# The second attention's projections from stacked fp16 halves in a whole language-model tower

## The chip, the cores and the metric

The kernel runs on one core of a Trainium2 chip, as one program. The metric is the time of the program on the device in microseconds. The core's engines work beside one another and meet at semaphores: TensorE (PE) for matmuls, VectorE (DVE), ScalarE (ACT) for activations, GpSimd (POOL), and SyncE (SP), which here issues DMAs.

## The reference

A tower for 16 sequences of 1024 tokens, 64 channels: a token convolution over 9 gathered embeddings, a softmax attention with 8 heads, a mixture of experts, a second attention, and a second mixture of experts. Each block adds to the residual h. The change lies in the second attention:

```python
xn = x / maximum(norm(x) * rsqrt(64), EPS) * g        # x is the layernormed h
uv = silu(xn @ W_uv + b_uv)                           # 64 -> 3 * 128
u, v, base = uv[:128], uv[128:256], uv[256:]
q = base * gamma[0] + beta[0]
k = base * gamma[1] + beta[1]
attn = square(relu(q @ k.T * rsqrt(128)))             # 1024 x 1024, no softmax
h = h + (u * (attn @ v)) @ W_o + b_o
```

## The kernel before

The program goes through the blocks one after another, each in its own function and its own hardware block, with a barrier of all engines between. h stays in SBUF as [128 tokens, 128 tiles, 64]. `emit_attention1` does the second attention. Each of its turns (`body(b, par, ...)`) works on batch b and prepares batch b+1, so there is a first turn without a batch of its own, which only prepares batch 0, then turn 0, seven passes of a hardware loop with two turns each, and a last turn that prepares nothing.

A turn has eight steps, m = 0 to 7, one for each tile of 128 keys. The order of every engine is written out by hand, and each engine takes its instructions in that order.

- PE: `scores(m)` makes key tile m against all 1024 queries in PSUM (`sps`, two buffers), with q and k in fp16 high and low parts, three products of each half of 512 queries. Then `attend(m-1)` adds v times the squared scores (`a_sb`) in `ops`, in fp32. Then, for m = 1 to 4, `operand(kind)` makes one of four things for the next batch in the one buffer `pps`: "xT" (eight transposes of the normalised tokens `xn`), "base", "u", and "v". At m = 5 comes `project()`, the output projection of the batch before, again in `pps`. Base and u are computed as weights x tokens, 128 features by 1024 tokens, in two matmuls of 512 columns; v as tokens x weights, in eight matmuls of 128 columns. All are fp32, and the trace shows each fp32 matmul (not the transposes) as two records. The bias is a 65th row: `xT` has a row of ones, `wuv` has the bias as its row 64.
- DVE: at each m a relu with scale, `sps` to `a_sb` (L1460). At m = 0 the gate u x `ops` (L1437), at m = 4 four passes that make q and k and their high parts from `base`, at m = 6 the addition of the projection to h and the mean of h, and at the end of the turn the variance.
- ACT: at each m the square of `a_sb` (L1494), and for m = 1 to 4 the reading of `pps`: a copy to `xT` (L1499), then SiLU to `base` (L1501), u and v (L1504). Each reading gives `p_free`, on which PE's next `operand` waits; it has one credit, so `pps` serves one at a time.
- POOL: for the next batch xn = (h - mean) x r1 x r2, three passes (L1330), and the low parts of q and k (L1337), and h - mean of the finished batch (L1341).

The weights of all blocks are loaded at the start of the kernel: `Weights.start` puts their DMAs on SP's queue (L86) inside the embedding block, in the order of the blocks. PE and DVE wait for them at the start of their block. `scaled` is what PE waits for at the start of the second attention; before, it stands for the row of ones.

The first attention and the first mixture of experts of this kernel already hold activations as a stack of two fp16 halves: x in fp16 in partitions 0 to 63, x minus that in fp16 in partitions 64 to 127, and both halves of the weights' rows alike, so that one matmul over 128 rows forms the product of a weight part with high plus low. Their rows are used below: L705 is v of the first attention, L690 its transposes, L1095 and L1152 the doubling of xn and the low half in the mixture of experts.

## Time and profile before

| | |
|---|---|
| median of 3 runs | 3029.02 us (3028.67 to 3031.84) |
| profiled execution | 3034.8 us, its span 3032.7 us |
| PE busy over the span | 2682.0 us (88%) |
| DVE, ACT, POOL busy | 2104.9, 1960.5, 1164.7 us |
| embedding, 0 to 242 us | PE busy 181.0 us, DMA engines 59% |
| first attention, 242 to 1700 us | PE busy 1350.7 us |
| first mixture of experts, 1700 to 2277 us | PE busy 512.9 us |
| second attention, 2277 to 2830 us | PE 528.9, DVE 291.9, ACT 210.4, POOL 142.2 us busy, granted clock 0.97 |
| of it, 2290 to 2297 us | PE 5.9 of 7 us busy, granted clock 0.50 |
| second mixture of experts and output, 2830 to 3032.7 us | PE busy 108.6 us, clock 0.75 |

A row of a timeline is one instruction, or several alike that follow each other (x4). PE's records overlap: a matmul's duration includes the way through the array, and what it costs in a stream is the distance from its start to the next one's. The bracket at the end of a row is the idle time of the engine just before, and what ended it.

### The profile page before, as it was taken

To read this page: it belongs to the slowest core of one execution; us is meant where nothing else is said; L and a number is where in the kernel's file an instruction comes from. 1 tells how busy PE (TensorE), PEld (TensorE's weight loads), DVE (VectorE), ACT (ScalarE), POOL (GpSimd) and SP (SyncE) were. 2 spreads that over 40 slices of the span, in tenths; PEclk is the share of its full clock that TensorE was granted. 3 is DMA by queue.
4 is the path that set the end of the run, shared out by engine and by line. 5 is a ranking of instruction groups with operands and counts; after the bars stand their busy time and mean duration, and the time that the engine had idled before them with its cause. 6 is when DMAs were issued, how large, how long until landed. Compare 5 with 4: busy or idle time off the path is not lost. (4 is left out here: it accounts for less than half of the span.)

```text
span 3032.7 us, 49380 instructions
## 1 busy us (share of the span) xinstructions
PE 2682.0 (88%) x18838; PEld 1059.0 (35%) x18838; DVE 2104.9 (69%) x2984; ACT 1960.5 (65%) x2875; POOL 1164.7 (38%) x1062
## 2 busy tenths in 40 slices
PE   6883999999999999999999499999988999999375
PEld 3441232322223323222332234444434544544221
DVE  3444989998998898899889745545534555555577
ACT  2332999999999999999999355555553334333153
POOL 5652443333234433333441334444432222221366
PEclk9995999999999999999999699999998999999697
DMA  7651211111111111111111021121110000000011
GB/s 195 179 159 28 50 44 34 48 42 43 33 48 48 35 41 42 48 35 41 48 43 27 1 80 62 57 84 56 58 55 1 0 0 0 0 0 0 9 54 49
DMA packets 86998, 142.41 MB, mean 47 GB/s; under 512 B 28257, under 2 KB 30498, under 8 KB 86946
## 3 DMA queue, kind: packets, MB, share of 16 engines
q1 hardware_dynamic: 75170, 99.74, 12.0%
q0 software_dynamic: 11776, 41.97, 4.7%
q8 instruction: 33, 0.54, 0.1%
q14 instruction: 19, 0.16, 0.0%
HBM read 78.19 MB, written 4.72 MB: 27 GB/s over the span
## 5 line engine op out<-in xcount | busy, mean ns | idle before, releaser
L742 DVE TENSOR_REDUCE nmax<-ring 128x1 f32<-128x1024 f32 x1024 | 1192.0, 1212 | 125.5 <-PE ring L668 122.5
L790 ACT ACTIVATE exps<-ring,nmax 128x1024 f32<-128x1024 f32 x1024 | 1139.9, 1114 | 112.4 <-DVE nmax L742 110.8
L668 PE MATMUL ring<-k_stack,q_stack 96*128 96x512 f16 x2048 | 625.3, 388 | 57.7 <-ACT exps L790 28.2
L682 PE MATMUL outT<-exps,vz 128*32 128x256 f32 x8192 | 640.5, 391 | 0.9 <-DVE gated L754 0.5
L824 POOL TENSOR_TENSOR vz<-v,rz 128x128 f32<-128x128 f32 x257 | 102.5, 399 | 894.2 <-DVE rz L749 830.5
L1074 ACT ACTIVATE hid<-hps,b 128x1024 f32<-128x1024 f32 x256 | 283.2, 1113 | 222.3 <-PE hps L1017 222.2
L682 PEld LDWEIGHTS outT<-exps,vz 128*32 128x32 f32 x8192 | 169.5, 108 | 418.0 <-issue 392.4
L1460 DVE TENSOR_SCALAR a<-sps 128x1024 f32<-128x1024 f32 x128 | 156.2, 1220 | 212.3 <-PE sps L1361 210.4
L1494 ACT ACTIVATE a<-a 128x1024 f32<-128x1024 f32 x128 | 135.3, 1057 | 254.0 <-DVE a L1460 254.0
L668 PEld LDWEIGHTS ring<-k_stack,q_stack 96*128 96x128 f16 x2048 | 123.0, 98 | 469.6 <-ACT exps L790 329.2
L1027 PE MATMUL yps<-hid,w 128*64 128x512 f32 x1024 | 270.2, 606 | 13.0 <-ACT hid L1074 13.0
L1372 PE MATMUL ops<-a,v 128*128 128x512 f32 x512 | 243.6, 598 | 10.4 <-ACT a L1494 9.7
L1123 POOL TENSOR_TENSOR acc<-acc,term 128x512 f32<-128x512 f32 x112 | 142.5, 1272 | 248.9 <-DVE term L1248 248.9
L1017 PE MATMUL hps<-xs,w1h 128*64 128x512 f16 x1024 | 200.2, 383 | 2.7 <-issue 2.7
L1017 PE MATMUL hps<-xs,w1l 128*64 128x512 f16 x1024 | 200.0, 382 | 0.0
L790 ACT ACTIVATION_READ_ACCUMULATOR exps<-ring,nmax 128x1 f32 x1024 | 198.2, 194 | 0.0
L1248 DVE SCALAR_TENSOR_TENSOR term<-yps,b,wb 128x512 f32<-128x512 f32 x112 | 84.0, 750 | 113.3 <-PE yps L1027 112.3
L247 POOL DMA_INDIRECT win<-in_table,idx x128 | 121.6, 950 | 86.7 <-PE psT L265 62.0
L1337 POOL TENSOR_TENSOR a_ql<-a_q,a_qh 128x1024 f16<-128x1024 f32 x16 | 42.0, 2627 | 282.1 <-DVE a_qh L1469 282.1
L265 PE MATMUL psT<-ident,win 128*128 128x128 f32 x640 | 95.7, 293 | 53.7 <-DVE winT L368 27.1
L836 POOL TENSOR_TENSOR split_lo<-split_in,split_hi 128x1024 f16<-128x1024 f32 x64 | 136.4, 2132 | 11.4 <-POOL split_hi L830 11.4
L368 DVE COPY winT<-psT 128x640 f32<-128x640 f32 x64 | 52.7, 823 | 126.3 <-PE psT L265 126.3
(247 smaller groups left out, 3526.4 us busy)
## 6 DMA issues: line engine op xcount, KB each, us to landing
wb<-m_spread SPq DMA_DIRECT2D x256, 128.0 KB, 2.9
q_stack<-split_hi SPq DMA_DIRECT2D x256, 64.0 KB, 2.0
k_stack<-split_hi SPq DMA_DIRECT2D x256, 64.0 KB, 2.0
q_stack<-split_lo SPq DMA_DIRECT2D x128, 64.0 KB, 2.0
k_stack<-split_lo SPq DMA_DIRECT2D x128, 64.0 KB, 2.0
out_h<-h SPq DMA_DIRECT2D x16, 256.0 KB, 2.0
win<-in_table,idx POOLq DMA_INDIRECT x128, 3.9
n_stack<-split_hi SPq DMA_DIRECT2D x16, 128.0 KB, 2.2
```

Source lines behind the costliest of these rows:

```text
L668: last = nc.tensor.matmul(tile[:, j * HALF:(j + 1) * HALF], q_st[e.group][:, e.head, e.tile * P:(e.tile + 1) * P], k_st[e.group][:, e.head ...
L682: last = nc.tensor.matmul(outT[h * DH:(h + 1) * DH, quarter], vz[:, e.n % EG, h * DH:(h + 1) * DH], e_sb[:, e.n % EG, h, quarter], start=f ...
L742: nc.vector.tensor_reduce(nmax[:, e.head:e.head + 1], ring[e.slot][:, :], axis=AX.X, op=ALU.max, negate=True).then_inc(max_done.sem, 1)
L790: nc.scalar.activation(e_sb[:, k, e.head, :], tile[:, :], ACT.Exp, bias=nmax[:, e.head:e.head + 1], scale=1.0, accum_out=zsum[:, k, e.head ...
L836: nc.gpsimd.tensor_tensor(lo[i][:, :], split_in[i][:, :], hi[i][:, :], ALU.subtract).then_inc(split_done.sem, 1)
L1017: last = nc.tensor.matmul(hps[ht % 2][half, cols], w1[:, ht, half], xs[par][:, cols], start=(n == 0), stop=(n == 1), skip_group_check=True)
L1027: last = nc.tensor.matmul(yps[expert % 2][half * D:(half + 1) * D, :], w2_sb[:, ht, :], hid[ht % 2][:, half * HALF:(half + 1) * HALF], sta ...
L1074: nc.scalar.activation(hid[ht % 2][:, :], hps[ht % 2][:, :], ACT.Gelu, bias=b1_sb[:, ht:ht + 1], scale=1.0 / WS).then_inc(gelu_done.sem, 1)
L1123: step(nc.gpsimd.tensor_tensor(acc[:, :], acc[:, :], term[e % 2][:, :], ALU.add))
L1372: last = nc.tensor.matmul(ops_[:, cols], v_sb[par][:, m * P:(m + 1) * P], a_sb[m % 2][:, cols], start=(m == 0), stop=(m == TILES - 1), ski ...
L1460: nc.vector.tensor_scalar(a_sb[m % 2][:, :], sps[m % 2][:, :], 0.0, S1 ** -0.5, ALU.max, ALU.mult).then_inc(relu_done.sem, 1)
L1494: nc.scalar.activation(a_sb[m % 2][:, :], a_sb[m % 2][:, :], ACT.Square).then_inc(a_ready.sem, 1)
```

## The change

In `emit_attention1` the tokens and the weights of the three projections are held in fp16 parts.

- POOL copies the finished xn to a second half of 64 columns, and PE transposes 128 columns of each tile, so that the tokens' channels stand twice, in partitions 0 to 63 and 64 to 127.
- ACT copies all 128 partitions to fp16 (`xs`), and gives `xs_high`. DVE, at m = 1 behind its relu, waits for that and replaces partitions 64 to 127 by the difference between PSUM and the fp16 value. It is now DVE that gives `p_free` for this step.
- The weights, in both halves of the partitions, are multiplied by 64 and split in high and low fp16 (`uvh`, `uvl`) once at the start; `scaled` comes at the end of that. Base and u take two matmuls of each 512 columns, v two for each tile and a third with 33 rows, of which two carry the high and low part of the bias row.
- The biases of base and u become operands of ACT's SiLU, and the factor 1/64 its scale.
- `xn_free` comes with the first matmul of base instead of the last of its first half.
- The weights' DMAs are ten instead of six: wuv twice, two columns and two rows of bias.
- At the end of the embedding block semaphores are set back that were left as they were.

```diff
--- before.py
+++ after.py
@@ -124,7 +124,11 @@
 
 def attention1_weights(ctx, nc, wuv, buv, gam, bet, wo, bo):
     w = Weights(ctx, nc, "a1")
-    w.uv = w.tensor("wuv", [D + 1, 3 * S1], (lambda t: t[0:D, :], wuv), (lambda t: t[D:D + 1, :], buv.unsqueeze(0)))
+    w.uv = w.tensor("wuv", [P, 3 * S1], (lambda t: t[UPPER, :], wuv), (lambda t: t[LOWER, :], wuv))
+    w.bu = w.tensor("buv_u", [P, 1], (whole, buv[0:S1].unsqueeze(1)))
+    w.bb = w.tensor("buv_base", [P, 1], (whole, buv[2 * S1:3 * S1].unsqueeze(1)))
+    v_row = buv[S1:2 * S1].unsqueeze(0)
+    w.bv = w.tensor("buv_v", [33, S1], (lambda t: t[0:1, :], v_row), (lambda t: t[32:33, :], v_row))
 
     w.gb = w.tensor("gb", [P, 4], (lambda t: t[:, 0:2], gam), (lambda t: t[:, 2:4], bet))
     w.wo = w.tensor("wo", [P, D], (whole, wo))
@@ -300,6 +304,8 @@
                 pe.wait_ge(read.sem, read.take())
             convolve(1)
             transpose_back()
+            for q in (cT_ready, out_read):
+                q.settle(pe)
 
         @block.scalar
         def _(act):
@@ -330,6 +336,8 @@
             turns(act, body)
             copy_conv()
             square()
+            for q in (conv_done, centred_done):
+                q.settle(act)
 
         @block.vector
         def _(dve):
@@ -378,6 +386,10 @@
             turns(dve, body)
             take_output(NB - 1)
             measure_variance(NB - 1)
+            for q in (out_done, e_chain, squared):
+                q.settle(dve)
+            dve.drain()
+            dve.sem_inc(out_read.sem, -1)
 
 
 
@@ -1270,8 +1282,12 @@
     with ExitStack() as ctx:
         sb = lambda name, shape, dt=F32: ctx.enter_context(nc.sbuf_tensor(name, shape, dt))
         w_sb, gb, wo_sb, bo_sb = w.uv, w.gb, w.wo, w.bo
-        xn = sb("xn1", [P, TILES, D])
-        xT = sb("xT1", [D + 1, T])
+        xn = sb("xn1", [P, TILES, 2 * D])
+        xs = sb("a1_xs", [P, T], F16)
+        uvh = sb("wuv_h", [P, 3 * S1], F16)
+        uvl = sb("wuv_l", [P, 3 * S1], F16)
+        bv2 = sb("bv_hl", [33, S1], F16)
+        ones = sb("ones1", [33, P], F16)
         base = sb("base", [P, T])
         u_sb, v_sb = ([sb(f"{n}1_{i}", [P, T]) for i in range(2)] for n in "uv")
         full = [sb(f"a1_{n}", [P, T]) for n in "qk"]
@@ -1287,6 +1303,7 @@
 
         s = lambda name, credits=0: Signal(ctx, nc, name, credits)
         scaled = s("scaled1")
+        xs_high = s("xs_high1")
         xn_ready = s("xn_ready1")
         xn_free = s("xn_free1", 1)
         p_done = s("p_done1")
@@ -1324,14 +1341,13 @@
                 if has_next:
                     nxt = 0 if b is None else b + 1
                     pool.wait_ge(xn_free.sem, xn_free.take())
-                    x = xn[:, :, :]
+                    x = xn[:, :, 0:D]
                     for n, (src, stat, op) in enumerate(((batch(h_sb, nxt), mean, ALU.subtract), (x, r1, ALU.mult),
                                                          (x, r2, ALU.mult))):
                         ins = nc.gpsimd.tensor_tensor(x, src, wide(batch(stat, nxt), D), op)
-                        if n < 2:
-                            ins.then_inc(pool_done.sem, 1)
-                            pool.wait_ge(pool_done.sem, pool_done.take())
-                    ins.then_inc(xn_ready.sem, 1)
+                        ins.then_inc(pool_done.sem, 1)
+                        pool.wait_ge(pool_done.sem, pool_done.take())
+                    nc.gpsimd.tensor_copy(xn[:, :, D:2 * D], x).then_inc(xn_ready.sem, 1)
                     for i in range(2):
                         pool.wait_ge(split.sem, split.take())
                         nc.gpsimd.tensor_tensor(low[i][1 - par][:, :], full[i][:, :], high[i][1 - par][:, :],
@@ -1380,18 +1396,22 @@
                 pe.wait_ge(p_free.sem, p_free.take())
                 if kind == "xT":
                     for t in range(TILES):
-                        last = nc.tensor.transpose(pps[0:D, t * P:(t + 1) * P], xn[:, t, :], ident[:, :])
+                        last = nc.tensor.transpose(pps[:, t * P:(t + 1) * P], xn[:, t, :], ident[:, :])
                 elif kind == "v":
                     for t in range(TILES):
-                        last = nc.tensor.matmul(pps[:, t * P:(t + 1) * P], xT[:, t * P:(t + 1) * P],
-                                                w_sb[:, S1:2 * S1], start=True, stop=True)
+                        for n, (left, right) in enumerate(((xs[:, t * P:(t + 1) * P], uvh[:, S1:2 * S1]),
+                                                           (xs[:, t * P:(t + 1) * P], uvl[:, S1:2 * S1]),
+                                                           (ones[:, :], bv2[:, :]))):
+                            last = nc.tensor.matmul(pps[:, t * P:(t + 1) * P], left, right, start=(n == 0),
+                                                    stop=(n == 2))
                 else:
                     col = 0 if kind == "u" else 2 * S1
                     for j in range(2):
-                        last = nc.tensor.matmul(pps[:, j * HALF:(j + 1) * HALF], w_sb[:, col:col + S1],
-                                                xT[:, j * HALF:(j + 1) * HALF], start=True, stop=True)
+                        cols = slice(j * HALF, (j + 1) * HALF)
+                        first = nc.tensor.matmul(pps[:, cols], uvh[:, col:col + S1], xs[:, cols], start=True, stop=False)
+                        last = nc.tensor.matmul(pps[:, cols], uvl[:, col:col + S1], xs[:, cols], start=False, stop=True)
                         if kind == "base" and j == 0:
-                            last.then_inc(xn_free.sem, 1)
+                            first.then_inc(xn_free.sem, 1)
                 last.then_inc(p_done.sem, 1)
 
             def project():
@@ -1425,12 +1445,21 @@
 
         @block.vector
         def _(dve):
-            w.wait(dve)
-            nc.vector.memset(xT[D:D + 1, :], 1.0).then_inc(scaled.sem, 1)
-
             def link(ins):
                 ins.then_inc(chain.sem, 1)
                 dve.wait_ge(chain.sem, chain.take())
+
+            w.wait(dve)
+            nc.vector.memset(ones[:, :], 1.0)
+            nc.vector.memset(bv2[:, :], 0.0)
+            nc.vector.tensor_scalar(w.bv[0:1, :], w.bv[0:1, :], WS, None, ALU.mult)
+            nc.vector.tensor_scalar(w.bv[32:33, :], w.bv[32:33, :], WS, None, ALU.mult)
+            link(nc.vector.tensor_scalar(w_sb[:, :], w_sb[:, :], WS, None, ALU.mult))
+            nc.vector.tensor_copy(bv2[0:1, :], w.bv[0:1, :])
+            nc.vector.tensor_copy(bv2[32:33, :], w.bv[32:33, :])
+            link(nc.vector.tensor_copy(uvh[:, :], w_sb[:, :]))
+            nc.vector.tensor_tensor(bv2[32:33, :], w.bv[32:33, :], bv2[32:33, :], ALU.subtract)
+            nc.vector.tensor_tensor(uvl[:, :], w_sb[:, :], uvh[:, :], ALU.subtract).then_inc(scaled.sem, 1)
 
             def gate_output(par):
                 dve.wait_ge(o_done.sem, o_done.take())
@@ -1461,6 +1490,10 @@
                                                 ALU.mult).then_inc(relu_done.sem, 1)
                     if m == 0 and has_prev:
                         gate_output(1 - par)
+                    if m == 1 and has_next:
+                        dve.wait_ge(xs_high.sem, xs_high.take())
+                        nc.vector.tensor_tensor(xs[LOWER, :], pps[LOWER, :], xs[LOWER, :],
+                                                ALU.subtract).then_inc(p_free.sem, 1)
                     if m == 4 and has_next:
                         dve.wait_ge(base_done.sem, base_done.take())
                         for i in range(2):
@@ -1479,7 +1512,7 @@
                     measure_mean(b)
                     measure_variance(b)
                 if settle:
-                    for q in (squared, chain, o_done, proj_done, s_done, base_done):
+                    for q in (squared, chain, o_done, proj_done, s_done, base_done, xs_high):
                         q.settle(dve)
             turns(dve, body)
 
@@ -1496,13 +1529,17 @@
                     if has_next and 1 <= m <= 4:
                         act.wait_ge(p_done.sem, p_done.take())
                         if m == 1:
-                            nc.scalar.activation(xT[0:D, :], pps[0:D, :], ACT.Copy).then_inc(p_free.sem, 1)
+                            nc.scalar.activation(xs[:, :], pps[:, :], ACT.Copy).then_inc(xs_high.sem, 1)
                         elif m == 2:
-                            nc.scalar.activation(base[:, :], pps[:, :], ACT.Silu).then_inc(p_free.sem, 1)
+                            nc.scalar.activation(base[:, :], pps[:, :], ACT.Silu, bias=w.bb[:, :],
+                                                 scale=1.0 / WS).then_inc(p_free.sem, 1)
                             act.drain().then_inc(base_done.sem, 1)
+                        elif m == 3:
+                            nc.scalar.activation(u_sb[1 - par][:, :], pps[:, :], ACT.Silu, bias=w.bu[:, :],
+                                                 scale=1.0 / WS).then_inc(p_free.sem, 1)
                         else:
-                            nc.scalar.activation((u_sb if m == 3 else v_sb)[1 - par][:, :], pps[:, :],
-                                                 ACT.Silu).then_inc(p_free.sem, 1)
+                            nc.scalar.activation(v_sb[1 - par][:, :], pps[:, :], ACT.Silu,
+                                                 scale=1.0 / WS).then_inc(p_free.sem, 1)
                 for _ in range(has_prev + (b is not None and not has_next)):
                     act.wait_ge(centred_done.sem, centred_done.take())
                     nc.scalar.activation(centred[:, :, :], centred[:, :, :], ACT.Square).then_inc(squared.sem, 1)
```

## Rows read from the trace of the kernel before

**Rows 1.** Busy table: stretch, length, busy us (count) by engine, clock, DMA, GB/s

```profile
2432.00:2800.00 368.00, 360.88 (x1423) 185.46 (x1421) 201.74 (x201) 145.43 (x145) 94.69 (x63) 1.00 0.00 0
```

**Rows 2.** Timeline of PE, one turn: start, us, engine, line, operation, [idle before]

```profile
2500.67 1.04 PE L1383 MATMUL pps<-ident,xn 128*64 128x128 f32 x8
2501.54 0.38 PE L1361 MATMUL sps<-a_qh,a_kh 128*128 128x512 f16 x1
...
2502.84 1.88 PE L1372 MATMUL ops<-a,v 128*128 128x512 f32 x4
2504.56 1.88 PE L1391 MATMUL pps<-xT,wuv 65*128 65x512 f32 x4
2506.28 0.38 PE L1361 MATMUL sps<-a_qh,a_kh 128*128 128x512 f16 x1
...
2509.29 1.88 PE L1391 MATMUL pps<-xT,wuv 65*128 65x512 f32 x4
...
2514.02 1.95 PE L1386 MATMUL pps<-wuv,xT 65*128 65x128 f32 x16
2515.81 0.38 PE L1361 MATMUL sps<-a_qh,a_kh 128*128 128x512 f16 x1
...
2521.85 1.88 PE L1372 MATMUL ops<-a,v 128*128 128x512 f32 x4
...
2532.05 1.95 PE L1372 MATMUL ops<-a,v 128*128 128x512 f32 x4 [0.69 <-ACT a L1494]
2533.84 1.04 PE L1383 MATMUL pps<-ident,xn 128*64 128x128 f32 x8
```

**Rows 3.** One line's instructions, L1152: ns min/median/max, first and last start

```profile
L1152 DVE TENSOR_TENSOR xs<-side,xs x32: 694/694/695, 1734.5 to 2214.2; 64x512 f16<-64x512 f32 x32
```

**Rows 4.** Timeline of ACT, the turn of rows 2

```profile
2501.74 1.02 ACT L1499 ACTIVATE xT<-pps 64x1024 f32<-64x1024 f32 x1 [0.75 <-PE pps L1383]
2504.30 1.06 ACT L1494 ACTIVATE a<-a 128x1024 f32<-128x1024 f32 x1 [1.54 <-DVE a L1460]
...
2519.60 1.06 ACT L1494 ACTIVATE a<-a 128x1024 f32<-128x1024 f32 x1 [2.56 <-DVE a L1460]
```

**Rows 5.** Timeline of DVE, the turn of rows 2

```profile
2503.04 1.22 DVE L1460 TENSOR_SCALAR a<-sps 128x1024 f32<-128x1024 f32 x1 [3.13 <-PE sps L1361]
...
2512.51 1.22 DVE L1460 TENSOR_SCALAR a<-sps 128x1024 f32<-128x1024 f32 x1 [3.51 <-PE sps L1361]
...
2518.35 1.21 DVE L1460 TENSOR_SCALAR a<-sps 128x1024 f32<-128x1024 f32 x1
```

**Rows 6.** Timeline of PE, first attention: first and last fp16 matmul of v

```profile
1630.39 0.23 PE L705 MATMUL ring<-wn_hi,n_stack 128*128 128x128 f16 x1
...
1631.24 0.22 PE L705 MATMUL ring<-wn_lo,n_stack 128*128 128x128 f16 x1
```

**Rows 7.** Timeline of PE, first attention: eight 128-wide transposes, then a score

```profile
332.40 1.07 PE L690 MATMUL ring<-ident,split_in 128*128 128x128 f32 x8
333.44 0.61 PE L668 MATMUL ring<-k_stack,q_stack 96*128 96x512 f16 x2
```

**Rows 8.** Timeline of PE, the stage's first turn, attend(5)

```profile
2324.56 1.99 PE L1372 MATMUL ops<-a,v 128*128 128x512 f32 x4 [0.43 <-ACT a L1494]
```

**Rows 9.** One line's instructions, L1095: POOL copy in the first MoE

```profile
L1095 POOL COPY xn<-xn x16: 607/609/612, 1726.7 to 2208.3; 128x512 f32<-128x512 f32 x16
```

**Rows 10.** Timeline of POOL, the turn of rows 2

```profile
2529.55 1.04 POOL L1330 TENSOR_TENSOR xn<-xn,stats 128x512 f32<-128x512 f32 x1 [0.19 <-POOL xn L1330]
```

**Rows 11.** Timeline of all engines, start of the second attention

```profile
2284.17 3.78 PE L1391 MATMUL pps<-xT,wuv 65*128 65x512 f32 x4 [1.17 <-ACT xT L1499]
...
2293.95 2.12 POOL L1337 TENSOR_TENSOR a_kl<-a_k,a_kh 128x1024 f16<-128x1024 f32 x1 [0.63 <-DVE a_kh L1469]
...
2297.53 0.64 PE L1361 MATMUL sps<-a_qh,a_kh 128*128 128x512 f16 x1
```

**Rows 12.** Timeline of all engines, the kernel's start: SP's queue

```profile
21.46 7.44 SPq L86 DMA_DIRECT2D wuv<-in_a_wuv  x1
```

## The prediction

> **What bounds the kernel now.** I read the table of slices first, to find where the changed code runs: the second attention is the stretch from 2277 to 2830 us of the table above, 18% of the span, and no other stretch computes anything new. Then the busy table of a long inner stretch of it [rows 1]: TensorE (PE) is busy 360.9 of 368 us at a granted clock of 1.00 (its 2.4 GHz level), DVE 202, ACT 145, POOL 95. So this stage is bound by PE, with small gaps. The stage does one batch per turn, and each turn does eight key tiles: scores(m), attend(m-1) and, for m = 1 to 4, one step of the next batch's projections (transposes, base, u, v). The timeline of one turn [rows 2] shows them back to back; a turn is 2533.84 - 2500.67 = 33.17 us. The last column shows where PE does stand still: 0.69 us ahead of attend(0) at 2532.05, waiting for ACT's square. Fifteen turns have such a projection for the next batch; the sixteenth has none, and a short prologue projects batch 0.
>
> **What the change does to PE, per turn.** Prices are distances between starts, since a matmul's own duration overlaps the next.
> Base: one fp32 projection runs from 2504.56 to 2506.28, 1.72 us [rows 2]. It is two matmuls of 512 columns, which appear as four records, 0.43 us each. In fp16 the same 512 columns cost 0.217 us: the six matmuls of scores run from 2501.54 to 2502.84 [rows 2]. New base: 2 halves x 2 = 4 x 0.215 = 0.86. Saved 0.86.
> u: the same instructions, from 2509.29 [rows 2], saved 0.86. The row count of 65 becomes 128, which costs nothing: the 128-row scores already stream at 0.217.
> v: now 2515.81 - 2514.02 = 1.79 us [rows 2]. It becomes 24 fp16 matmuls of 128 columns. The first attention has exactly this form, high and low parts, 128x128: 15 steps from 1630.39 to 1631.24, 0.057 us each [rows 6]. 24 x 0.057 = 1.36. Saved 0.43. A third of the 24 is the bias row (33 rows x 128), a form that isn't in the trace; I bound it by the same 0.057 below and by today's fp32 step of 1.79 / 16 = 0.112 above. With all 24 at 0.112, v costs 2.69, 0.9 more than now. I take 0.057, the row nearest in form.
> Transposes: 64 columns of xn become 128. Now 2501.54 - 2500.67 = 0.87 us [rows 2]; the 128-wide ones of the first attention take 333.44 - 332.40 = 1.04 [rows 7]. Costs 0.17.
> Together 0.86 + 0.86 + 0.43 - 0.17 = 1.98 us less PE work in a turn.
>
> A page weighs against the v term. By rows 6 small matmuls stream at 0.057 us, weight loads hidden. The Trainium skill (TensorE: Matmul & The Clock Gate, Back-to-back issue gap) says that in a real kernel a stream of weight load and matmul at 128 columns settles at about 81 ns each. By that v would be 24 x 81 ns = 1.94 us, an estimate from that page, and would lose 0.15 us instead of saving 0.43. I go by the rows.
>
> **Is PE still what ends last?** I checked each chain that hands PE its input.
> (a) The new DVE subtraction. The copy to fp16 stays on ACT at 1.02 us from 2501.74 [rows 4] (twice the partitions; the 128-row activations beside it take no longer). Then DVE, which would be idle, forms the low half. The first MoE does it on 512 columns in 0.694 us [rows 3]; one of 1024 lies between 1.22 (a DVE pass over 128x1024 of PSUM [rows 5]) and 2 x 0.694 = 1.39. With hand-overs of at most 0.20 us (PE's scores end at 2502.84, DVE starts at 2503.04 [rows 2, 5]), it starts at 2502.96 and ends at 2504.2 or 2504.35. PE wants it at 2504.56 for base. No wait, 0.2 to 0.35 us to spare.
> (b) That subtraction is queued ahead of relu(2), which now starts at 2503.04 [rows 5]; it slips 1.15 us, so ACT's square for it slips from 2504.30 to about 2505.45 and ends at 2506.5 [rows 4]. PE's attend(2) would come at 2506.28 + 1.30 - 0.86 = 2506.7. It holds by 0.2 us, and by nothing at the upper price. This is the tightest place. If it fails, PE waits up to 0.3 us in each turn, 4.5 us in all.
> (c) The end of the v step. DVE does relu(4) at 2512.51, four passes that form q and k, and relu(5) at 2518.35 [rows 5]; ACT squares it until 2519.60 + 1.06 = 2520.66 [rows 4]; PE's attend(5) starts at 2521.85 [rows 2], 1.19 later. The chain starts from scores(4), after base and u but ahead of v, so only v's 0.43 us comes out of the 1.19. It holds. In the first turn there is no output projection between, and PE already waits 0.43 us there [rows 8]: in that turn v's saving is lost, and the turn saves 1.55.
> (d) The stall of 0.69 at attend(0) hangs on the DVE and ACT chain that begins at m = 6, behind all the changed work. It stays as it is.
> (e) POOL's copy of xn to the other half: 0.61 us [rows 9] and one more hand-over of 0.19 [rows 10]. xn was complete at 2530.59 [rows 10], with it at 2531.4; the transposes start at 2533.84 [rows 2]. 2.4 us to spare, so nothing.
> The biases and scales that go into ACT's activations add no instruction.
>
> **Once-only costs.** Prologue: PE now waits for the scaled and split weights before its first transpose. DVE gets three passes over 384 columns and seven small operations; by 1.22 us for 1024 columns [rows 5] some 1.4 us for the three and at most 2 for the rest, about 3.3 in all. Before that point POOL needs about as long for xn, and its copy adds 0.8. So transposes start 0.8 us later (1.3 if DVE ends last). The subtraction and its hand-over add 1.4. Base takes 3.78 us there [rows 11], twice its 1.88 of the inner turns [rows 2] (the granted clock of that stretch is 0.50, the 1.2 GHz level), and loses half, 1.9. Net 0.3 to 0.8 later for q and k, whose last part ends at 2293.95 + 2.12 = 2296.07 [rows 11]. But the first scores start at 2297.53 [rows 11], because PE is still busy with v until then, and u and v become shorter. New start about 2296.9: 0.5 saved (from 1 lost to 1.5 gained).
> Start of the kernel: SP's queue gets four more weight loads, and the one large one takes 7.44 us to issue [rows 12], while the gathers of the embedding share the DMA engines. The added 96 KB is loaded behind the weights needed early. Bounds 0 and 3 us; I take 0.5, since only the sharing of the engines can hurt.
> The semaphore resets at the end of the embedding stand beside a barrier that every engine waits at: 0, at most 0.3.
>
> **Sum.** 14 turns x 1.98 = 27.7; first turn 1.55; prologue 0.5; start -0.5. Total 29.3 us. The profiled execution took 3034.8 us (span 3032.7), so it would be 3005.5. The median of the runs is 5.8 us below it, 3029.0; I give the time against that: 2999.7.
>
> **Rivals.**
> B, small matmuls don't stream or DVE is late. v's 24 steps cost up to 0.112 each, or place (b) fails, or both. For: the 33-row form isn't in the trace, and (b) has 0.2 us to spare. Against: rows 6. v at 0.112: a turn saves 0.65, in all about 10 us, 3019. Only the waits at (b): 29.3 - 4.5 = 24.8, 3004. With v halfway, at 0.084, it costs 2.02 and loses 0.23 where the forecast saves 0.43: 14 x 0.66 = 9.2 less, 20 us saved, 3009. I put B there.
> The rate of the page named above would give 24 x 0.024 = 0.58 us less in a turn than rows 6, so 14 x 0.58 = 8 less and 3008, an estimate from the Trainium skill (TensorE: Matmul & The Clock Gate).
> C, the gain is hidden. PE is relieved, and the chain through DVE, which is queued in order, ends last in each turn; then the saving shrinks to what the gaps left by (b) and (c) allow. For: DVE carries 202 of 368 us and gets 1.2 more in a turn. Against: the spare times above. If relu(2)'s slip ran on through the next two steps, 1 us per turn would be lost: 15 us left, 3014.
> D, slower. The clock of PE falls to its 1.2 GHz level within a turn, since PE now has about as much waiting but less work around it. Price: each microsecond at the lower level loses half of itself, so the saving of 1.98 is gone once 4 us of each turn run at it. If 6 us did, each turn loses 1.0 and the kernel 15 us: 3044. Against: clock 1.00 through the whole inner stretch with its stalls [rows 1], which don't grow.
> E, the change doesn't do what it says: the fp16 pairs would have to cost as much as the fp32 matmul. The scores in the same turn show they don't [rows 2].
>
> **How the numbers follow.** Forecast 0.70, B 0.18, C 0.07, D 0.02, E 0.03. The forecast's own spread is from 2994.5 (transposes free, prologue at its best, no loss at the start: 2.5 + 1.0 + 0.5 more) to 3004 (waits at (b)). To hold 8 in 10 the range takes in most of B: 2994.5 to 3011. Faster by over 0.2% (6.1 us, about what a measurement of this kernel tells from no change): forecast, B, and C, 0.95; within 0.2%: E, 0.03; slower: D, 0.02.
>
> **What would show it.** The turn, between two transposes, at 31.2 us against 33.17. Base and u at 0.86 us, v at 1.36 between starts, transposes at 1.04. The subtraction at 1.2 to 1.4 us, and no idle time of PE ahead of base and attend(2). The stall at attend(0) still 0.7. If v reads above 2 us, or PE waits for ACT or DVE in the m = 2 step, B is right; if the turn is 32 us with PE idle by a microsecond more, C; if the granted clock of the inner stretch is under 1.00, D. An embedding that ends over 1 us later would show that I priced the weight loads too low.

## The result, and the profile after

| | before | after |
|---|---|---|
| median, 7 runs each on the same chip | 3029.02 us (3027.26 to 3032.76) | 3024.12 us (3018.52 to 3025.89) |
| ratio | | 0.9976, 95% interval 0.9965 to 0.9987 |
| profiled execution, its span | 3034.8, 3032.7 us | 3021.7, 3019.9 us |
| second attention | 558.7 us | 552.2 us |
| mean turn of it, inner turns | 33.01 us | 32.65 us |

The change gains 5 us, 0.24%, where 29 were forecast. "Second attention" here and below is the time between the first reciprocal over 128x128 of the layernorm ahead of it and that of the layernorm behind it: 2273.18 to 2831.91 us before, 2266.24 to 2818.47 after. It is 6.5 us shorter. The two profiled executions differ by more, 13 us, because the embedding and the first mixture of experts happened to run 4.1 and 2.5 us faster; more on that below.

The same busy table as [rows 1], of the changed kernel:

```profile
2432.00:2800.00 368.00, 360.33 (x1531) 177.96 (x1530) 217.14 (x211) 146.26 (x145) 100.71 (x73) 1.00 0.00 0
```

PE is as busy as it was, 360 of 368 us, at a full clock. DVE has 15 us more. So PE is still what this stage waits for, and the question is what PE does with its time. Its timeline over one turn, against [rows 2]:

```profile
2522.34 1.96 PE L1388 MATMUL ops<-a,v 128*128 128x512 f32 x4 [0.94 <-ACT a L1527]
2524.13 1.04 PE L1399 MATMUL pps<-ident,xn 128*128 128x128 f32 x8
2525.01 0.38 PE L1377 MATMUL sps<-a_qh,a_kh 128*128 128x512 f16 x1
...
2528.02 0.38 PE L1411 MATMUL pps<-a_xs,wuv_h 128*128 128x512 f16 x1
...
2528.88 0.38 PE L1377 MATMUL sps<-a_qh,a_kh 128*128 128x512 f16 x1
...
2530.18 1.88 PE L1388 MATMUL ops<-a,v 128*128 128x512 f32 x4
2531.89 0.38 PE L1411 MATMUL pps<-a_xs,wuv_h 128*128 128x512 f16 x1
...
2535.77 0.22 PE L1405 MATMUL pps<-wuv_h,a_xs 128*128 128x128 f16 x1
2535.83 0.22 PE L1405 MATMUL pps<-wuv_l,a_xs 128*128 128x128 f16 x1
2535.98 0.23 PE L1405 MATMUL pps<-bv_hl,ones 33*128 33x128 f16 x1
2536.14 0.23 PE L1405 MATMUL pps<-wuv_h,a_xs 128*128 128x128 f16 x1
...
2538.77 0.39 PE L1377 MATMUL sps<-a_qh,a_kh 128*128 128x512 f16 x1
...
2544.82 1.88 PE L1388 MATMUL ops<-a,v 128*128 128x512 f32 x4
...
2554.71 1.95 PE L1388 MATMUL ops<-a,v 128*128 128x512 f32 x4 [0.39 <-ACT a L1527]
2556.50 1.04 PE L1399 MATMUL pps<-ident,xn 128*128 128x128 f32 x8
```

Read from start to start. Base takes 2528.88 - 2528.02 = 0.86 us, and u begins in the same form at 2531.89. The transposes take 2525.01 - 2524.13 = 0.88. But v takes 2538.77 - 2535.77 = 3.00 us, where it took 1.79 in fp32 and 1.36 were forecast. The starts inside it tell where the time goes: 0.06 from the high to the low weights (2535.77, 2535.83), then 0.15 to the bias matmul (2535.98), then 0.16 to the next tile (2536.14). The bias matmul sums over 33 rows of the array, its neighbours over 128. The weight loads (PEld) of the same place:

```profile
2535.77 0.10 PEld L1405 LDWEIGHTS pps<-wuv_l,a_xs 128*128 128x128 f16 x1 [0.33 <-issue]
2535.97 0.09 PEld L1405 LDWEIGHTS pps<-bv_hl,ones 33*128 33x128 f16 x1
2536.13 0.10 PEld L1405 LDWEIGHTS pps<-wuv_h,a_xs 128*128 128x128 f16 x1
2536.15 0.10 PEld L1405 LDWEIGHTS pps<-wuv_l,a_xs 128*128 128x128 f16 x1
```

The load for the bias matmul starts at 2535.97, 0.14 us after the matmul of 2535.83 has begun and 0.01 ahead of its own matmul. The load for the next tile's first waits in the same way until 2536.13. The loads for the low weights (2535.77, 2536.15) are not held: they start with the matmul ahead of their own.

The chain through ACT and DVE that the prediction watched, against [rows 4, 5]:

```profile
2525.21 1.02 ACT L1532 ACTIVATE a_xs<-pps 128x1024 f16<-128x1024 f32 x1 [0.74 <-PE pps L1399]
2528.78 1.06 ACT L1527 ACTIVATE a<-a 128x1024 f32<-128x1024 f32 x1 [2.55 <-DVE a L1489]
```

```profile
2526.26 1.23 DVE L1495 TENSOR_TENSOR a_xs<-pps,a_xs 64x1024 f16<-64x1024 f32 x1 [2.89 <-ACT a_xs L1532]
2527.52 1.23 DVE L1489 TENSOR_SCALAR a<-sps 128x1024 f32<-128x1024 f32 x1
```

ACT copies until 2526.23, DVE subtracts from 2526.26 to 2527.49, and PE starts base at 2528.02 without having waited. Relu(2) then starts at 2527.52, the square at 2528.78, and attend(2) at 2530.18 shows no idle time ahead of it. Counted from the first transpose of the turn, relu(2) starts at 3.39 us, where it started at 2.37: it is 1.0 us later and still covered. Attend(5), at 2544.82, doesn't wait either.

### The profile page after: what moved, and what is told of

It reads as the page before. It is cut to its first block and busy times, and to the rows that moved or that the text cites. A ratio compares the mean times of both kernels' runs of the same rounds, so it can differ in the third digit from the quotient of the medians.

```text
span 3019.9 us, 49699 instructions
## 1 busy us (share of the span) xinstructions
PE 2664.9 (88%) x18966; PEld 1038.7 (34%) x18966; DVE 2131.1 (71%) x3009; ACT 1961.7 (65%) x2875; POOL 1174.4 (39%) x1078
## 5 line engine op out<-in xcount | busy, mean ns | idle before, releaser
L1388 PE MATMUL ops<-a,v 128*128 128x512 f32 x512 | 243.4, 598 | 11.8 <-ACT a L1527 11.1
```

Source lines behind the costliest of these rows:

```text
L1388: last = nc.tensor.matmul(ops_[:, cols], v_sb[par][:, m * P:(m + 1) * P], a_sb[m % 2][:, cols], start=(m == 0), stop=(m == TILES - 1), ski ...
```

## The experiments

Theory T: the row count of v's bias matmul costs the gain. A change of the row count from one matmul to the next makes the weight load wait, 16 times in each v. Rival R1: the third matmul of a tile is slow by itself. Rival R2: DVE's queue took over as the bound. All kernels start from the changed one; e4, e5, e6 and e8 have e1's edit too. Their medians were taken against the kernel before, on one chip for the first four (3034.66 us there) and on another for the last four (3030.90).

| kernel | v's step | inner turns (alternating) | second attention | median us | ratio to before (95%) |
|---|---|---|---|---|---|
| before | 1.79 | 32.86, 33.17 | 558.7 | 3029.02 | |
| after | 3.00 | 32.37, 32.92 | 552.2 | 3024.12 | 0.9976 (0.9965 to 0.9987) |
| e1_bias128 | 1.34 | 30.69, 31.25 | 528.0 | 3002.15 | 0.9890 (0.9873 to 0.9906) |
| e3_bias_first | 1.46 | 30.91, 31.46 | 531.4 | 3003.48 | 0.9895 (0.9878 to 0.9911) |
| e2_no_bias | 0.90 | 30.25, 30.81 | 521.8 | 2997.21 | 0.9873 (0.9857 to 0.9890) |
| e6_no_sub | 1.35 | 30.69, 31.26 | 527.0 | 2998.65 | 0.9880 (0.9864 to 0.9897) |
| e4_bias97 | 1.37 | 30.73, 31.28 | 528.5 | 3001.52, one run | |
| e5_bias64 | 3.00 | 32.37, 32.92 | 552.2 | 3024.82, one run | |
| e7_snake | 2.17 | 31.53, 32.08 | 539.7 | 3008.08, one run | |
| e8_late_wait | as e1 | 30.69, 31.25 | 525.3 | 2999.78 | 0.9898 (0.9882 to 0.9915) |

### e1_bias128: the bias matmul with 128 rows

```diff
-        bv2 = sb("bv_hl", [33, S1], F16)
-        ones = sb("ones1", [33, P], F16)
+        bv2 = sb("bv_hl", [P, S1], F16)
+        ones = sb("ones1", [P, P], F16)
```

> The changed kernel, with the bias matmul of v widened from 33 to 128 rows (more rows of ones against rows of zeros, the same sum). Theory T: in the changed kernel v's step takes 3.0 us instead of the 1.36 forecast because each tile switches the row count 128, 128, 33 and back, and the switch breaks the overlap of weight load and matmul (0.15 to 0.16 us to the next start instead of 0.06). Then all 24 matmuls stream at 0.057, the step takes 1.4 us, a turn loses 1.6 us, the second attention (552.2 us between the reciprocals that open and close it) falls by about 24 to 528, and the kernel is about 29 us, 1.0%, faster than before. Rival R1: the third matmul of a tile is slow by itself (a third accumulation on the same 128 columns, or its operands): then 3.0 us stays and the stage stays at 552. Rival R2: DVE's queue ends last: the step shrinks, but PE waits elsewhere, and the stage falls by less than 8 us.

The timeline of PE of this kernel, v's first matmuls and what follows the last, and attend(0) of two later turns:

```profile
2531.74 0.22 PE L1405 MATMUL pps<-wuv_h,a_xs 128*128 128x128 f16 x1
2531.79 0.22 PE L1405 MATMUL pps<-wuv_l,a_xs 128*128 128x128 f16 x1
2531.85 0.22 PE L1405 MATMUL pps<-bv_hl,ones 128*128 128x128 f16 x1
...
2533.08 0.38 PE L1377 MATMUL sps<-a_qh,a_kh 128*128 128x512 f16 x1
...
2549.00 1.96 PE L1388 MATMUL ops<-a,v 128*128 128x512 f32 x4 [0.39 <-ACT a L1527]
...
2580.25 1.96 PE L1388 MATMUL ops<-a,v 128*128 128x512 f32 x4 [0.94 <-ACT a L1527]
```

And its weight loads:

```profile
2531.74 0.10 PEld L1405 LDWEIGHTS pps<-wuv_l,a_xs 128*128 128x128 f16 x1 [0.33 <-issue]
2531.79 0.10 PEld L1405 LDWEIGHTS pps<-bv_hl,ones 128*128 128x128 f16 x1
2531.85 0.10 PEld L1405 LDWEIGHTS pps<-wuv_h,a_xs 128*128 128x128 f16 x1
```

v's step is now 2533.08 - 2531.74 = 1.34 us, 0.056 per matmul, and each load starts with the matmul ahead of the one it is for. Twice the rows cost nothing; 24 matmuls with the same sums went from 3.00 to 1.34. The stage fell by 24.2 us to 528.0, 24 were expected. R1 and R2 both fall: the third accumulation is as quick as the others, and the 1.66 us that v lost came out of the turn in full (32.65 to 30.97, 1.68).

This also settles the rate of small matmuls that the prediction weighed: with loads and matmuls in turn, 24 of them run at 0.056 us here. The Trainium skill (TensorE: Matmul & The Clock Gate, Back-to-back issue gap) puts such a stream at about 81 ns; the runs of this kernel show the lower figure that the same section has for isolated matmuls.

### e3_bias_first: 33 rows, but all eight bias matmuls together

```diff
-                    for t in range(TILES):
-                        for n, (left, right) in enumerate(((xs[:, t * P:(t + 1) * P], uvh[:, S1:2 * S1]),
...
+                    for n, right in ((0, bv2), (1, uvh), (2, uvl)):
+                        for t in range(TILES):
+                            left = ones[:, :] if n == 0 else xs[:, t * P:(t + 1) * P]
+                            rhs = bv2[:, :] if n == 0 else right[:, S1:2 * S1]
...
```

> The changed kernel with 33 rows as they are, but the eight bias matmuls of v issued first, one after another, then the eight with the high and the eight with the low weights: the same 24 matmuls with one or two switches of the row count instead of 16. T: about 24 x 0.057 + 0.2 = 1.6 us for the step, the stage at about 531. R1: if a 33-row matmul, or the third on its columns, is slow by itself, the eight still cost 0.2 to 0.26 each, the step 2.5 to 3.0 us, the stage 545 to 552. R2: step short, stage over 544.

In this order part of v's sum is lost (which part, and why, stays open), so it is read for its time alone.

```profile
2530.50 1.88 PE L1388 MATMUL ops<-a,v 128*128 128x512 f32 x4
2532.31 0.62 PE L1405 MATMUL pps<-bv_hl,ones 33*128 33x128 f16 x8
2532.86 0.62 PE L1405 MATMUL pps<-wuv_h,a_xs 128*128 128x128 f16 x8
2533.32 0.61 PE L1405 MATMUL pps<-wuv_l,a_xs 128*128 128x128 f16 x8
2533.77 0.38 PE L1377 MATMUL sps<-a_qh,a_kh 128*128 128x512 f16 x1
```

Eight matmuls of 33 rows take 2532.86 - 2532.31 = 0.55 us: seven steps of 0.056 and one of 0.15 where the row count changes. So a 33-row matmul among its like costs what any other does. The stage, 531.4, lies 3.4 us above e1. In v itself are 0.12 us of it in each turn (1.46 against 1.34). The switch into v shows ahead of it: attend(3) to the first bias matmul is 2532.31 - 2530.50 = 1.81 us, and 2531.89 - 2530.18 = 1.71 in the changed kernel, where a matmul of 128 rows follows. Together 0.22 us a turn, 3.3 in 15.

### e2_no_bias: v without the bias matmuls

```diff
-                                                           (xs[:, t * P:(t + 1) * P], uvl[:, S1:2 * S1]),
-                                                           (ones[:, :], bv2[:, :]))):
+                                                           (xs[:, t * P:(t + 1) * P], uvl[:, S1:2 * S1]))):
```

> The changed kernel without v's bias matmuls (v lacks its bias, so this leaves out a part of the computation): the upper bound of what they cost. T and R1: 16 x 0.057 = 0.9 us for the step, the stage about 552.2 - 15 x 2.1 = 521 if PE stays the bound; there are 0.3 us to spare at attend(5), so perhaps 1 or 2 us more. R2: the stage hardly falls, over 544.

The stage is 521.8 against 521 expected, 6.2 us below e1 for 128 matmuls less, 0.05 each. So even here PE sets the end of the turn, and the bias as a matmul is worth 6 us in all when it keeps its row count, 30 when it doesn't.

### e6_no_sub: e1 without DVE's subtraction

```diff
-                        dve.wait_ge(xs_high.sem, xs_high.take())
-                        nc.vector.tensor_tensor(xs[LOWER, :], pps[LOWER, :], xs[LOWER, :],
-                                                ALU.subtract).then_inc(p_free.sem, 1)
...
-                            nc.scalar.activation(xs[:, :], pps[:, :], ACT.Copy).then_inc(xs_high.sem, 1)
+                            nc.scalar.activation(xs[:, :], pps[:, :], ACT.Copy).then_inc(p_free.sem, 1)
```

> The kernel with the 128-row bias, and without DVE's subtraction, ACT's copy freeing the buffer as before the change (the lower half of the token stack then repeats the high part instead of holding the low part, so the projections are wrong): what the new DVE step and the slip of relu(2) behind it cost. Forecast: they are covered, so the stage is within 2 us of the 128-row kernel's, and only the prologue gains 1.2 us. R2: 0.3 to 1 us in each turn, 5 to 15 us less.

The inner turns are the same to 0.01 us, 30.69 and 31.26. The stage is 1.0 us shorter, and the prologue accounts for it: from the first transposes to the second are 20.25 us, 21.50 with the subtraction. The new DVE step and the wait it brings are free in the turns.

### e4_bias97, e5_bias64: what about the row count

```diff
-                                                           (ones[:, :], bv2[:, :]))):
+                                                           (ones[0:97, :], bv2[0:97, :]))):     # e4
+                                                           (ones[0:64, :], bv2[0:64, :]))):     # e5
```

> The kernel with the 128-row bias, with 97 rows of it instead. The sum is the same. What is it about the row count that breaks the stream? T1: the number of 32-row groups of the array; 97 rows need all four, as 128 do, so v stays at 1.36 us and the turn at 31.0 (mean of two). T2: any change of the row count; then v is 3.0 us again and the turn 32.6.

```profile
2528.69 0.22 PE L1405 MATMUL pps<-wuv_l,a_xs 128*128 128x128 f16 x1
2528.75 0.22 PE L1405 MATMUL pps<-bv_hl,ones 97*128 97x128 f16 x1
2528.81 0.22 PE L1405 MATMUL pps<-wuv_h,a_xs 128*128 128x128 f16 x1
```

> The same with 64 rows. T1: two groups instead of four, as with 33 rows: v at 3.0 us, the turn at 32.6, the second attention at 552. T2: the same. If only partly filled groups hurt (33 is one row over a group), v at 1.36 and 528.

```profile
2538.55 0.22 PE L1405 MATMUL pps<-wuv_l,a_xs 128*128 128x128 f16 x1
2538.70 0.23 PE L1405 MATMUL pps<-bv_hl,ones 64*128 64x128 f16 x1
2538.86 0.23 PE L1405 MATMUL pps<-wuv_h,a_xs 128*128 128x128 f16 x1
```

97 rows beside 128 stream at 0.06, and the stage is 528.5. 64 beside 128 cost 0.15 and 0.16, and stage and turns are those of 33 rows to within 0.03 us. So neither the change of the number as such nor a partly filled group of 32 rows does it.

T1, the number of 32-row groups, fits these four sizes (four groups for 97 and 128, two for 33 and 64). It does not fit the kernel before, which has three groups beside four and pays nothing:

- 65 rows (three groups), fp32 [rows 2]: attend(1), with base of 65 rows behind it, takes 2504.56 - 2502.84 = 1.72 us, and base, with a score of 128 rows behind it, 2506.28 - 2504.56 = 1.72. Both are four steps of 0.43. v's sixteen steps of 65 rows take 0.112 each, the last of them into a score of 128 rows.
- 96 rows (three groups), fp16: in the first attention a matmul of 128 rows and 512 columns (L698) starts at 350.42 and the score of 96 rows behind it (L668) at 350.64, 0.22 us later, as among equals. Other such pairs are up to 0.47 us apart; all have a wait for a buffer between them, so the shortest bounds what the change costs.

The kernel before also has the costly case. In its embedding (L276, fp32) the step from 128 to 64 rows takes 0.52 us each of 16 times, where it is 0.43 among equals. So what fits all sizes on record is whether a matmul covers more than 64 rows: 65, 96, 97 and 128 go together at no cost, and 33 or 64 beside 128 pay. 65 rows in fp16 were not tried.

The Trainium skill (TensorE: Matmul & The Clock Gate, Part 3: Packing small matmuls, The mechanism) says in its list of what overlaps that a weight load overlaps running matmuls only when its row groups differ from theirs; its text ahead of the list also names a load into a background weight buffer. These runs go against the list: loads for the same four groups run under the matmul ahead (e1: a load at 2531.79, the matmul ahead of it from 2531.79), and it is the load for 33 or 64 rows behind 128, or the other way round, that is held. Whether the load is what holds the matmul, or both are held by one thing, the records don't tell.

### e7_snake: half as many switches

```diff
+                        trio = ((xs[:, t * P:(t + 1) * P], uvh[:, S1:2 * S1]),
+                                (xs[:, t * P:(t + 1) * P], uvl[:, S1:2 * S1]), (ones[:, :], bv2[:, :]))
+                        for n, (left, right) in enumerate(trio if t % 2 == 0 else trio[::-1]):
```

> The changed kernel, 33 rows, with the order of the three matmuls turned round in every second tile (high, low, bias, then bias, low, high), so that the row count switches 8 times in v instead of 16. The same sum. If each switch has its own price of (3.0 - 1.36) / 16 = 0.10 us: v at 2.2 us, the turn 0.8 shorter than the changed kernel's, 31.8, the second attention at about 540. If the price is one of each bias matmul: no change, 552.

```profile
2528.91 0.22 PE L1405 MATMUL pps<-wuv_l,a_xs 128*128 128x128 f16 x1
2529.06 0.28 PE L1405 MATMUL pps<-bv_hl,ones 33*128 33x128 f16 x2
2529.28 0.23 PE L1405 MATMUL pps<-wuv_l,a_xs 128*128 128x128 f16 x1
```

The two bias matmuls in the middle are one row of the timeline. The 0.15 stands ahead of the pair (2528.91 to 2529.06); from its start to the next matmul are 0.22 us, one quick step between the two and one slow one behind them. The turn is 31.8 instead of 32.65, the stage 539.7, 12.5 below the changed kernel for 8 x 15 switches less: 0.10 us for each, the same as 24.2 us over 16 x 15 in e1.

### e8_late_wait: e1, with the wait for the weights behind the first transposes

```diff
-            pe.wait_ge(scaled.sem, scaled.take())
...
+                    if b is None and m == 2:
+                        pe.wait_ge(scaled.sem, scaled.take())
                     if has_next and 1 <= m <= 4:
```

> The kernel with the 128-row bias, with PE's wait for the split weights moved from the start of the block to before base, so the first transposes don't wait for DVE. In the changed kernel they start 10.0 us after the reciprocal that closes the block before, 7.9 in the kernel before; the last DVE pass ends at 2276.15 and POOL's xn at 2274.6. Expected: 8.4 us, the second attention 1.6 us shorter than with the 128-row bias alone, so 526.4. The measured time is too coarse for it: the same as the 128-row kernel, 1.1% faster than before. Rival: the DVE subtraction is queued behind the same weight passes, so it gains less, 0 to 1 us.

What it is about, in the timeline of all engines at the start of the stage in the changed kernel:

```profile
2270.62 1.04 POOL L1347 TENSOR_TENSOR xn<-h,stats 128x512 f32<-128x512 f32 x1 [7.67 <-SPq L1282]
...
2270.78 0.97 DVE L1455 TENSOR_SCALAR buv_v<-buv_v 1x128 f32<-1x128 f32 x1
2271.74 2.16 POOL L1347 TENSOR_TENSOR xn<-xn,stats 128x512 f32<-128x512 f32 x2
2271.76 1.11 DVE L1456 TENSOR_SCALAR buv_v<-buv_v 1x128 f32<-1x128 f32 x1
2272.88 1.24 DVE L1457 TENSOR_SCALAR wuv<-wuv 128x384 f32<-128x384 f32 x1
2273.97 0.62 POOL L1350 COPY xn<-xn 128x512 f32<-128x512 f32 x1
...
2274.67 0.22 DVE L1459 CAST bv_hl<-buv_v 1x128 f16<-1x128 f32 x1
...
2275.59 0.56 DVE L1462 TENSOR_TENSOR wuv_l<-wuv,wuv_h 128x384 f16<-128x384 f32 x1
...
2276.25 1.94 PE L1399 MATMUL pps<-ident,xn 128*128 128x128 f32 x8 [16.13 <-DVE wuv_l L1462]
```

POOL has xn ready at 2274.59, but PE starts at 2276.25, when DVE is through with the weights. The two scalings of a single row of 128 (2270.78 and 2271.76) take 0.97 and 1.11 us while POOL works beside them. They end at 2271.74 and 2272.86, each 0.08 us after one of POOL's passes (2271.66, 2272.79), and the first cast of one row ends at 2274.66, 0.07 after POOL's copy; the same cast right behind it (2274.67), with POOL idle, takes 0.22. So DVE's short passes end with POOL's here. No run tried them without POOL beside them. PE's timeline in e8, the first transposes and the first scores:

```profile
2278.96 1.94 PE L1398 MATMUL pps<-ident,xn 128*128 128x128 f32 x8 [14.57 <-POOL xn L1350]
...
2293.57 0.39 PE L1376 MATMUL sps<-a_qh,a_kh 128*128 128x512 f16 x1 [1.22 <-POOL a_kl L1353]
```

The same two in e1:

```profile
2283.07 1.94 PE L1399 MATMUL pps<-ident,xn 128*128 128x128 f32 x8 [16.14 <-DVE wuv_l L1462]
...
2297.61 0.61 PE L1377 MATMUL sps<-a_qh,a_kh 128*128 128x512 f16 x1 [1.22 <-POOL a_kl L1353]
```

The transposes now start 8.5 us behind the reciprocal, 10.0 in e1, as expected. The stage is 2.8 us shorter (528.03 to 525.25), 1.2 more than expected. The second row of each fence shows where from: in e8 the first matmuls of the scores have 0.39 us, in e1 0.61. The granted clock was 1.00 in e8 from 2296 on, and 0.50 in e1 and in the kernel before until 2300. From the first score to the second batch's transposes e8 takes 5.69 us, eight of the other nine kernels 6.96 to 6.99, and e3 7.37. So the moved wait accounts for 1.5 us and the clock for 1.3. PE had done the same work ahead of it in both, 1.5 us earlier behind the reciprocal in e8, so the clock's part may belong to that execution alone; one profile each can't tell. The whole kernel's time does not show the difference.

## Why the prediction was wrong

The size was wrong, and the time fell outside the range. The sign and the place were right, and so was the mechanism for base and u; for v it was not. Point by point:

- **Base and u: right.** 0.86 us saved in each, 2528.02 to 2528.88 against 1.72.
- **v: wrong, and this is the step that failed.** The term was 24 x 0.057 = 1.36, saved 0.43. It measured 3.00, lost 1.21. The rows it rested on [rows 6] have 128 rows in every matmul. The prediction did name the 33-row matmul as a form that isn't in the trace, and then bounded it by the time of one matmul (0.057 to 0.112). The cost isn't in the 33-row matmul (e3) but in the change ahead of it and behind it (e1, e7), 0.10 us each: 8 x (0.06 + 0.15 + 0.16) = 3.0. The upper bound of 2.69 us for the step was too low for the same reason: a bound for an unseen operation was taken from a stream of equals. The trace of the kernel before did have such a change, from 128 to 64 rows in the embedding, 0.52 us where equals take 0.43. The difference to the forecast, 1.64 us in each of 14 turns and 0.4 each in the first turn and the prologue, is 24 us; e1 gives back just that.
- **Transposes: too dear.** 0.17 was charged for 128 columns, 0.88 was measured against 0.87 before. The 1.04 of [rows 7] holds more than transposes: the steps inside it are 0.11, but the first is 0.14, and the last, into the wait of the 96-row score behind, 0.24.
- **Place (a) and (b), the subtraction and what is queued behind it: right.** The subtraction took 1.23 us, PE waited for neither, and e6 puts their price in the turns at 0.
- **Place (c), the chain behind m = 4: right.** In the first turn PE waited 0.43 us there [rows 8]; the longer v now fills that, so the first turn of the changed kernel saves 1.19 us (31.20 to 30.01) where the others save 0.37. With the quick v of e1 it saves 1.59, the forecast's 1.55, where the others save 2.04.
- **Place (d), the wait ahead of attend(0): nearly.** It was to stay at 0.7. It alternates, since a loop pass has two turns: 0.69 and 0.38 before, 0.94 and 0.39 now, also in e1. That is 0.12 us in a mean turn, and with the transposes it closes the sum: 0.86 + 0.86 - 1.21 - 0.01 - 0.12 = 0.38, measured 0.37. Why the wait at the loop's end grew by 0.25 is open; e6 shows that the subtraction isn't it.
- **POOL's copy: right.** No transposes of an inner turn wait for xn.
- **Prologue: too good by about 1 us.** 0.5 saved was forecast, 0.6 was lost (0.2 in e1). The first transposes start 2.1 us later after the reciprocal (10.0 against 7.9) instead of 0.8 to 1.3: DVE's passes on the weights took 5.5 us (2270.61 to 2276.15), where 3.3 were reckoned from a pass that had DVE's time to itself; those beside POOL's passes took longer, as e8's rows show. The time from there to the second batch's transposes fell by 1.5 (23.41 to 21.92), in e1 by 1.9.
- **Start of the kernel: 0.5 charged, nothing seen.** The first reciprocal came at 243.5 us before and at 239.4 after. But the eight kernels of the experiments, with that same embedding code, have it between 237.6 and 243.8, e1 at 243.4. The embedding varies by that much from one execution to another, and no cost or gain of the added loads stands out from it.

Of the rivals, B is the one that its own sign (v above 2 us) points to: it had the right term, and the wrong reason and size, 3009 for a v at 0.084 a matmul, where 0.125 was measured. C and D don't occur: the clock of the inner stretch is 1.00, and e6 rules C out. The low end of the forecast's spread is not the sum of its terms, which give 2999.7 - 4.0 = 2995.7 and not 2994.5; nothing hangs on it here.

With the switches priced, the forecast would have been 29.3 - 24 = 5 us saved, and the medians differ by 4.9. That they agree so closely is in part luck: the transposes give back 2.4 us, the wait at attend(0) and the prologue take 1.7 and 1.1, and the start of the kernel can't be read to half a microsecond. With 128 rows in the bias, a change of two lines, the kernel takes 0.989 of the time before on the same chip, 3002 against 3035 us; the forecast's ratio was 0.990.

## What to carry to other kernels

When a small matmul is added to a stream, look at whether it and its neighbours all cover more than 64 rows, not only at its own cost: padding a 33-row bias matmul with zeros to 128 rows was worth 24 us of 3024 here. Putting the odd ones back to back (e7) was worth what the number of switches says; all of them in one run (e3) came close to padding in time, but lost part of v's sum. When an operation isn't in the trace, bound what it does to its neighbours as well as its own time, and look through the other stages for a change of form like it.

## What was new of the hardware

- Between fp16 matmuls of 128 columns at the 2.4 GHz level, a change from 128 to 33 or 64 rows or back costs 0.10 us (0.15 to 0.16 from start to start, not 0.056), and the record of weight loads shows the load held until the matmul ahead is well under way. 97 rows beside 128, and in the kernel before 65 (fp32) and 96 rows beside 128, cost nothing. A change from 128 to 33 rows behind an fp32 matmul of 512 columns costs 0.10 us too (e3).
- fp32 transposes of 128 instead of 64 columns take the same time, 0.88 and 0.87 us for eight.
- DVE's passes over a single row of 128 elements took 0.97 and 1.11 us and one over 128x384 took 1.24 while POOL was at work on xn, and the short ones ended 0.08 us after one of POOL's passes; with POOL idle a cast of a single row took 0.22 and a pass over 128x384 (2275.59) 0.56. That POOL is the cause was not tried.
